# A new lane layout for the first attention, the router's small steps shared with GpSimd, and an order seven turns deep, in a decoder layer

## The edit

- Values of the first attention: `vp` holds for each pair of heads both halves of the 128 lanes, so that one matmul of Y contracts over 128 rows for two heads. Y is 32 matmuls of 128x32 weights instead of 64 of 64x32, and lies in one bank. V is made by 16 matmuls of 32 output rows instead of 2 of 128, and is moved by two copies instead of one.
- First scores: 32 matmuls of 128 columns instead of 16 of 256.
- Router: the sign of the logits is turned, and the exponential's bias takes the place of VectorE's subtraction. VectorE has 11 steps instead of 16. GpSimd has 7 new ones (`gshare0` to `gshare6`), among them both products of `gate`.
- All order lists are new. The lags go up to 6 instead of 4; the steady loop covers turns 1 to 25 instead of 1 to 27, and the lists that fill and drain are longer.

```diff
-GATE_STEPS = 16
-GEPS_STEP = 14
+GATE_STEPS = 11
+SHARE_STEPS = 7
...
-    ("Q2_3", "B6", 2), ("K", "B7", 4), ("Q", "B2", 4), ("S2_0", "P2", 2), ("AC0", "P3", 1),
...
+    ("Y", "B5", 5), ("V", "B4", 6), ("FF5", "B1", 0), ("Q", "B5", 6), ("V2_1", "B4", 3),
...
-FIRST_TURN, LAST_TURN = 1, NT - 5
+FIRST_TURN, LAST_TURN = 1, NT - 7
...
-        vp = sb("vp", [P, VALUE_PAD + NR * H * PART])
+        vp = sb("vp", [P, NB, PARTS, NZ * PITCH])
...
-        p1 = sb("p1", [P, NB, NR, NV, T])
+        p1 = sb("p1", [P, PARTS, NB, NZ, T])
...
-                for r in range(NR):
-                    last = mm(ps("V")[:, C * r:C * r + C], xT[:, P * r:P * r + P], w_attn_sb[:, 2 * C:3 * C])
+                w_v = w_attn_sb[:, 2 * C:3 * C].rearrange("p (g z n) -> p z g n", z=2, n=NZ * HD)
+                for b in range(NB):
+                    for z in range(2):
+                        for half in range(2):
+                            rows = 64 * z + 32 * half
+                            last = mm(ps("V")[rows:rows + 32, T * b:T * b + T], xT[:, T * b + 32 * half:T * b + 32 * half + 32], w_v[:, z])
...
-                for r in range(NR):
+                for b in range(NB):
                     for g in range(PARTS):
-                        for s in range(2):
-                            rows, b = slice(PART * g, PART * g + PART), 2 * r + s
-                            done = mm(ps(f"S1_{g}")[64 * s:64 * s + 64, NV * T * r:NV * T * r + NV * T], kT[rows, b], qm[rows, b].rearrange("p v t -> p (v t)"))
-                            if r == NR - 1 and s == 1:
+                        for z in range(2):
+                            rows = slice(PART * g, PART * g + PART)
+                            done = mm(ps(f"S1_{g}")[64 * z:64 * z + 64, NZ * T * b:NZ * T * b + NZ * T], kT[rows, b], qm[rows, b, NZ * z:NZ * z + NZ].rearrange("p v t -> p (v t)"))
...
-                for r in range(NR):
-                    for v in range(NV):
+                for b in range(NB):
+                    for v in range(NZ):
                         for g in range(PARTS):
-                            for s in range(2):
-                                keys, place = slice(64 * s, 64 * s + 64), VALUE_PAD + PART * (H * r + NV * g + v) - HD * v
-                                last = mm(ps("Y")[PART * g:PART * g + PART, 512 * s + T * r:512 * s + T * r + T], vp[keys, place:place + PART], p1[keys, g, r, v],
-                                          v == 0, v == NV - 1)
+                            last = mm(ps("Y")[PART * g:PART * g + PART, T * b:T * b + T], vp[:, b, g, PART * v:PART * v + PART], p1[:, g, b, v], v == 0, v == NZ - 1)
...
-                move("V", tile, vp[:, VALUE_PAD:].rearrange("p (n c) -> p n c", c=PART)[:, :, 0:HD], ps("V")[:, 0:NR * C].rearrange("p (n c) -> p n c", c=HD))
+                for z in range(2):
+                    rows = slice(64 * z, 64 * z + 64)
+                    last = copy(vp[rows].rearrange("p b g (v q) -> p (b g) v q", v=NZ)[:, :, :, NZ * HD * z:NZ * HD * z + HD],
+                                ps("V")[rows, 0:TOK].rearrange("p (n v c) -> p n v c", v=NZ, c=HD))
...
-                nc.scalar.activation(prob[:, :, 0:E], logit[:], ACT.Exp).then_inc(logit_exp_ready, 1)
+                for r in range(NR):
+                    last = nc.scalar.activation(prob[:, r, 0:E], logit[:, r], ACT.Exp, bias=less_peak[:, r:r + 1], scale=-1.0)
...
-                if k == 1:
-                    return V.tensor_tensor(logit[:], logit[:], by_row(lmax), ALU.subtract)
...
-                if k == 9:
-                    return V.scalar_tensor_tensor(tall[:], lsum[:], TOP_EPS, tsum[:], ALU.mult, ALU.add)
-                if k == 10:
-                    return V.scalar_tensor_tensor(gsum[:], tall[:], TOP_EPS, tsum[:], ALU.mult, ALU.max)
-                if k == 11:
-                    for job in ("FF3", "FF7"):
-                        wait_emptied(dve, job, tile - 1)
-                    return V.tensor_tensor(gate[:], prob[:, :, 0:E], left[:, :, 0:E], ALU.subtract)
...
-                if k == GEPS_STEP:
-                    wait(dve, base3_ready, NR * tile)
-                    return V.scalar_tensor_tensor(geps[:], tsum[:], TOP_EPS, tinv[:], ALU.mult, ALU.mult)
-                return V.tensor_tensor(gate[:], gate[:], by_row(ginv), ALU.mult)
...
+                    dve.wait_ge(share_steps, SHARE_STEPS * tile + 3)
+                    return V.tensor_reduce(gsum[:], either[:], AX.X, ALU.max)
+                return V.reciprocal(ginv[:], gsum[:])
...
+            def share_step(tile, k):
+                if k == 0:
+                    wait(pool, share_steps, SHARE_STEPS * tile)
+                    pool.wait_ge(gate_steps, GATE_STEPS * tile + 2)
+                    return G.tensor_tensor(scaled[:], lsum[:], top_eps[:], ALU.mult)
+                if k == 1:
+                    pool.wait_ge(gate_steps, GATE_STEPS * tile + 5)
+                    return G.tensor_tensor(tall[:], scaled[:], tsum, ALU.add)
+                if k == 2:
+                    return G.tensor_tensor(either[:, :, 0], tall[:], top_eps[:], ALU.mult)
+                if k == 3:
+                    pool.wait_ge(gate_steps, GATE_STEPS * tile + 8)
+                    for job in ("FF3", "FF7"):
+                        wait_emptied(pool, job, tile - 1)
+                    return G.tensor_tensor(gate[:], prob[:, :, 0:E], left[:, :, 0:E], ALU.subtract)
+                if k == 4:
+                    pool.wait_ge(gate_steps, GATE_STEPS * tile + 9)
+                    return G.tensor_tensor(scaled[:], tsum, tinv[:], ALU.mult)
+                if k == 5:
+                    wait(pool, base3_ready, NR * tile)
+                    return G.tensor_tensor(geps[:], scaled[:], top_eps[:], ALU.mult)
+                pool.wait_ge(gate_steps, GATE_STEPS * (tile + 1))
+                return G.tensor_tensor(gate[:], gate[:], ginv[:].unsqueeze(2).broadcast_to([P, NR, E]), ALU.mult)
```

More of the change, by code:

```diff
@@ L27 @@
 NV = PART // HD
-VALUE_PAD = PART - HD
+NZ = NV // 2
+PITCH = PART + HD
 DK = 64
@@ L71 @@
-        allow1@4 gate2@0 pieces0@4 gate3@0 row_inv0@2 gate4@0 p1_0@4 gate5@0 pieces1@4 gate6@0 p1_1@4 allow2@4
+        var3@-1 gate0@0 x1_lo@3 gate1@0 stats2@1 gate2@0 allow0@5 gate3@0 gate4@0 var2@1 pieces0@5 projected@4 gate5@0 p1_0@5
+        allow1@5 pieces1@5 gate6@0 p1_1@5 gate7@0 gate8@0 stats1@4 gate9@0 allow2@5 var1@4 gate10@0 pieces2@5 allow3@5 p1_2@5
+        pieces3@5 p1_3@5 weigh0@0 weigh1@0 row_max0@3 less_max0@3 row_max1@3 row_sum0@3 less_max1@3 row_inv0@3 weigh2@0 attended@2
+        row_sum1@3 weigh3@0 logits@1 stats3@0 row_inv1@3
@@ new lines @@
+        Q2_1@1 Q2_3@1 PT1b@0 Q2_2@1 PT1a@0 PT0b@0 Q@4 S2_0@1 AC0@0 S2_1@1 Y@3 V@4 AC1@0 V2_3@1 V2_1@1 V2_2@1 V2_0@1 S1_0@4 S1_1@4
+        S1_2@4 S1_3@4 WO0@0 WO1@0 K2_2@2 K@5 K2_0@2 K2_1@2 PR@3 X1T@2 K2_3@2 PT0a@1 Q2_0@2 Q2_2@2 PT0b@1 Q2_1@2 PT1a@1 Q2_3@2 V@5 Y@4
+        S2_0@2 Q@5 AC0@1 S2_1@2 V2_1@2 PT1b@1 V2_3@2 AC1@1 WO0@1 V2_2@2 S1_0@5 V2_0@2 S1_1@5 S1_2@5 S1_3@5 K2_2@3 K2_0@3 WO1@1 K2_1@3
+        PT0b@2 PR@4 X2T@0 K2_3@3 LG@0 X1T@3 PT0a@2 PT1a@2 PT1b@2 Q2_0@3 Q2_2@3 Q2_3@3 Q2_1@3 FF5@0 FF0@0 FF4@0 AC0@2 Q@6 FF1@0 AC1@2
@@ L96 @@
[L96 to L99, removed]
@@ L100 @@
-        norm2@0 queries@4 mPT1b@1 mY@3 exp0@2 mAC1@1 exp1@2 mV2_2@2 relu0@4 mX2T@0 square0@4 relu1@4 square1@4 relu2@4 logit_exp@0
-        mV2_3@2 square2@4 relu3@4
+        queries@0 kK@0 relu0@0 square0@0 relu1@0 square1@0 relu2@0 square2@0 relu3@0 square3@0 experts_hi@0 mV@0 heads_hi1@0
+        heads_hi2@0 kK@1 heads_hi0@0 mY@0 queries@1 mV@1 relu0@1 square0@1 relu1@1 square1@1 relu2@1 norm1@0 square2@1 relu3@1
+        square3@1 mK2_2@0 mK2_3@0 queries@2 kK@2 mY@1 mV@2 mK2_0@0 relu0@2 square0@2 x1_hi@0 relu1@2 mK2_1@0 relu2@2 square1@2
@@ new lines @@
+        mQ2_0@0 kK@3 square2@2 relu3@2 square3@2 mQ2_1@0 mQ2_2@0 mQ2_3@0 queries@3 mV2_2@0 exp0@0 mV@3 norm1@1 mY@2 exp1@0 mV2_3@0
+        mV2_1@0 relu0@3 relu1@3 square0@3 mV2_0@0 square1@3 mK2_2@1 x1_hi@1 relu2@3 mK2_0@1 square2@3 relu3@3 mQ2_0@1 mPT0a@0 mK2_1@1
+        square3@3 kK@4 mQ2_1@1 mQ2_3@1 mK2_3@1 mQ2_2@1 mPT1b@0 mPT0b@0 mPT1a@0 queries@4 mAC0@0 exp0@1 mV@4 mAC1@0 mV2_3@1 mY@3
+        mV2_1@1 mV2_2@1 exp1@1 mV2_0@1 relu0@4 square0@4 relu1@4 relu2@4 square1@4 square2@4 mK2_2@2 norm1@2 relu3@4 mK2_0@2 x1_hi@2
@@ new lines @@
+        kK@5 mK2_3@2 mQ2_0@2 square3@4 mPT0a@1 mQ2_1@2 mQ2_2@2 mPT1a@1 mQ2_3@2 mK2_1@2 mPT0b@1 mY@4 mV@5 queries@5 mAC0@1 exp0@2
+        mPT1b@1 mV2_1@2 mAC1@1 mV2_3@2 exp1@2 mV2_2@2 norm2@0 mV2_0@2 relu0@5 square0@5 relu1@5 square1@5 mK2_2@3 relu2@5 relu3@5
+        square2@5 mK2_0@3 mK2_1@3 mPT0b@2 mX2T@0 norm1@3 mK2_3@3 x1_hi@3 mPT0a@2 logit_exp@0 square3@5 mQ2_0@3 mPT1a@2 mQ2_2@3
+        mPT1b@2 mQ2_1@3 mQ2_3@3 base3@0 mAC0@2 mAC1@2 mV2_1@3 kK@6 mV2_2@3 queries@6 norm2@1 exp0@3 exp1@3 mY@5 mV@6 mX2T@1
@@ L108 @@
[L108 to L111, removed]
@@ L112 @@
-        allow2@4 gate6@0 stats1@3
```

(99 more changed lines are left out.)

104 lines of the change are left out of this document (40 added, 64 removed), and 16 rows, old and new, of the table JOBS.

## What the kernel has to compute

```python
x = layernorm(x + polymax_attention(x, W_attn, W_proj))     # 16 heads of 8, causal, T = 64
x = layernorm(x + cross_attention(x, ctx, WQ, WK, WV, WO) + bO)   # 16 heads of 64, softmax
x = layernorm(x + moe(x, router_w, router_b, expert_w))

# polymax: s > 0 -> (s^2 + 1) / 1000;  -100 <= s <= 0 -> (1 - s / 100) / 1000;  else 0
# moe:
logits = tokens @ router_w.T + router_b                     # 16 experts
probs = softmax(logits)
top_p = top_6(probs); top_p = top_p / (sum(top_p) + 1e-10)
gate = scatter(top_p)
acc = maximum(sum(gate), 1e-10)
out = sum_e(x @ expert_w[e] * gate[:, e]) / acc + 1e-10 * sum(top_p)
```

## Baseline

| | |
|---|---|
| median of 3 runs | 1055.31 us (1054.46 to 1058.92) |
| profiled execution, its own time | 1056.21 us |
| span of the profile | 1054.4 us |
| PE busy | 966.8 us, 92% |
| VectorE (DVE) busy | 945.4 us, 90% |
| ScalarE (ACT) busy | 747.5 us, 71% |
| GpSimd (POOL) busy | 394.7 us, 37% |
| mean granted TensorE clock | 0.986 |
| chain that ended last, by engine | PE 55%, issue 17%, DVE 17%, ACT 5% |

### One profiled run, no edit

One profiled execution on the slowest core, in us unless ns is written; L12 is line 12 of the kernel. 1 busy time (PEld: TensorE's weight loads), 2 busy tenths in 40 slices (PEclk: granted clock), 3 DMA queues, 4 the chain that ended last, 5 costly groups with the idle time before them and its releaser, 6 DMA issues.

```text
span 1054.4 us, 47071 instructions
## 1 busy us (share of the span) xinstructions
PE 966.8 (92%) x18264; PEld 853.8 (81%) x18264; DVE 945.4 (90%) x2984; ACT 747.5 (71%) x1542; POOL 394.7 (37%) x681
## 2 busy tenths in 40 slices
...
DMA packets 41868, 21.00 MB, mean 20 GB/s; under 512 B 18912, under 2 KB 40928, under 8 KB 41824
## 3 DMA queue, kind: packets, MB, share of 16 engines
...
## 4 chain that ended last, share of the span: by engine, by line
PE 55%; issue 17%; DVE 17%; ACT 5%; DVEq 2%; POOL 1%; SPq 1%; DMA 0%; ACTq 0%; POOLq 0%
PE ps L422 49%; PE ps L547 4%; DVE gate L906 3%; DVE allowed L818 2%; ACT oT L611 2%; ACT relu L638 2%; DVE sums L854 1%; DVE stats L771 1%; DVE ps L825 1%; DVE left L890 1%; PE ps L570 1%; DVE p L830 1%; DVE x1T_lo L786 1%; SPq L394 1%; DVEq L865 1%
## 5 line engine op out<-in xcount | busy, mean ns | idle before, releaser
L854 DVE SCALAR_TENSOR_TENSOR sums<-ps,gate,sums 128x128 f32<-128x128 f32 x896 | 237.1, 336 | 3.7 <-ACT x L726 3.0
L973 POOL TENSOR_TENSOR p<-p,rowinv 128x1024 f32<-128x1024 f32 x64 | 121.9, 1905 | 82.4 <-DVE rowinv L807 82.4
L611 ACT ACTIVATE q2T<-ps 128x512 f32<-128x512 f32 x128 | 76.3, 597 | 88.4 <-PE ps L422 87.8
L963 POOL TENSOR_TENSOR rstd<-mv,ln_eps_tile 128x2 f32<-128x2 f32 x96 | 18.9, 197 | 288.3 <-DVE mv L777 288.2
L422 PEld LDWEIGHTS ps<-wo_sb,oT 128*128 128x128 f32 x1024 | 119.3, 192 | 3.4 <-ACT oT L611 0.7
L422 PE MATMUL ps<-wo_sb,oT 128*128 128x128 f32 x1024 | 120.1, 275 | 0.3 <-ACT oT L611 0.3
L422 PE MATMUL ps<-ex_hi,x2T_hi 128*128 128x512 f32 x256 | 107.8, 421 | 4.8 <-DVE sums L854 3.1
L726 ACT ACTIVATE x<-residual,shift,rstd 128x128 f32<-128x128 f32 x192 | 84.1, 486 | 38.9 <-POOL shift L968 37.9
L793 DVE TENSOR_REDUCE rowmax<-ps 128x16 f32<-128x1024 f32 x64 | 77.5, 1211 | 30.1 <-PE ps L422 30.1
L422 PE MATMUL ps<-ex_lo,x2T_hi 128*128 128x512 f32 x256 | 101.9, 398 | 0.0
L422 PE MATMUL ps<-ex_hi,x2T_lo 128*128 128x512 f32 x256 | 101.4, 396 | 0.0
...
## 6 DMA issues: line engine op xcount, KB each, us to landing
...
```

The lines of the kernel that those rows point to most:

```text
L611: return nc.scalar.activation(dst, src, ACT.Copy, scale=scale, bias=bias)
L854: done = V.scalar_tensor_tensor(after, ps(f"FF{4 * r + q}")[:, C * e:C * e + C], gate[:, r, 4 * q + e:4 * q + e + 1], before, ALU.mult, AL ...
L973: G.tensor_tensor(weights, weights, rowinv[:, r].unsqueeze(2).broadcast_to([P, H, T]), ALU.mult).then_inc(p2_ready, 1)
```

## A guess before measuring

TensorE was taken to bound the turn once VectorE is relieved. Saving 0.4 us of work and 0.5 of waits a turn gives 29 us over 32 tiles, less 3 at the ends: 1029 us, between 1015 and 1045.

## Measured

Faster: a run takes 4.3% less time than it did.

Measured: 1010.87 us (median of 4 runs, 1009.73 to 1011.32) against 1054.96 us before; the ratio is 0.957, with a 95% interval of 0.955 to 0.960. The forecast was 1029 us, in a range of 1015 to 1045: the direction came out, the size did not.

What follows compares the result with a forecast made beforehand.

Steps and rivals of the forecast that it cites:

- VectorE bounds the turn together with TensorE before, and no longer after: Steady turn: both engines busy 97.5% before; VectorE then needs about 26.8 us a turn and only TensorE bounds it.
- The steady turn falls from 30.2 to 29.3 us: Steady stretch: 0.9 us a turn saved, from a turn of 30.19 us to a period of 29.3.
- 0.5 us of its waits: TensorE's idle time, steady turn: 0.5 of 0.78 us won, by the product gone ahead of x1T and the deeper order.
- the work term: TensorE's matmuls, steady turn: halving Y's saves 0 to 0.74 us, taken as 0.4 net of finer V and scores.
- The deeper pipeline gives back 3 us at its ends: Filling and draining the pipeline: the greater depth costs 3 us of the 29 us won over 32 tiles.
- The router frees 2.6 us of VectorE a turn, 1.34 of them the gate product: VectorE, each turn: gate product (1.34), sum into tall (0.71) and small operations go, one reduction comes; 2.6 us less, estimated.
- GpSimd has room for seven small steps: GpSimd, each turn: busy 12.3 us, so it can take on the seven small steps.
- The way to the slower side named in the forecast: Finer matmuls cancel Y's saving, ends idle some 25 us more, 0.5 us a turn won: near 1065 us; slower had 0.07.

## Looking back

### Why the direction was right and the size wrong

All the kernels side by side (turn from ScalarE's copy of x2T; ends = span less 32 turns; pauses = idle time of TensorE in which it waits for nothing that the profile shows, in the first 210 us and from 880 us on; cT_lo is the low part of the second attention's context, which GpSimd makes for TensorE):

| kernel | median us, ratio to before | turn us | ends us | pauses us |
|---|---|---|---|---|
| before | 1055 | 30.17 | 89 | 20.2 |
| before, transposes of the heads ahead of the second K | 1050, 0.995 | 30.16 | 83 | 20.4 |
| old order, new router, GpSimd steps ahead of cT_lo | 1063, 1.008 | 30.39 | 89 | 19.1 |
| old order, new layout | 1045, 0.990 | 30.24 | 76 | 10.0 |
| old order, layout and router, GpSimd steps ahead of cT_lo | 1061, 1.007 | 30.79 | 72 | 10.0 |
| old order, layout and router, GpSimd steps behind it | 1038, 0.983 | 29.94 | 78 | 11.0 |
| new order, new layout, old router | 1021, 0.968 | 29.50 | 75 | 9.0 |
| after: new order, layout and router | 1011, 0.957 | 29.29 | 72 | 8.6 |

**The main cause of the measured time is the new order of the steps.** With layout and router in both kernels, the new order took the time from 1038 to 1011 us, 27 of the 44 us; with the old router it took it from 1045 to 1021 us, 23 to 24. The layout alone was worth 10 us, and the router 7 in the old order (with its GpSimd steps well placed) and 10 to 11 in the new one. The new order is one change in these runs: its deeper lags, its sequence inside a turn and its lists at the two ends were not tried apart, but for one position in the first list (below). The granted TensorE clock, 0.986 before and after, has no part in it.

The "ends" of the table are good to some 5 us. The two kernels that differ only in the place of three GpSimd steps have 72 and 78 us of them, because only the 27 turns of the steady loop got longer, and 32 are taken off. By the turns of the loop alone, 27 before and 25 after, the whole change won 22 to 24 us in its turns and 21 to 23 at its ends.

**"VectorE bounds the turn together with TensorE before, and no longer after" fits the runs.** The layout alone left the turn where it was (30.24 against 30.17 us) with VectorE still 97.5% busy, and TensorE still waited for VectorE's low part of x1T, 3.5 us of 300 (5.9 before). With the router too, the turn fell to 29.94, VectorE's share to 91%, and that wait was gone. But 1.7 us a turn of VectorE's busy time before were no work of its own (the gate product, below).

**"The steady turn falls from 30.2 to 29.3 us" was right in its sum (29.29), and in part by luck.** It was put together from 0.4 us saved in TensorE's work (Y, net of the finer V and scores) and 0.5 us of its waits. By the profile's books the split looks right: booked idle time fell from 0.78 to 0.14 us a turn, busy time from 29.4 to 29.15. But the work term was mis-sized. From start to start, Y saves 0.38 us in the layout alone, the scores cost 0.09 and V 0.13, so 0.16 us net and not 0.4. And the waits did not turn into a shorter turn by themselves: in the old order both changes of the work took booked idle time from 0.78 to 0.32, and the turn fell by only 0.23 us (30.17 to 29.94), because TensorE's booked busy time rose to 29.6 us with less work in it. The other 0.65 us came with the new order, which the forecast had as a help to the waits alone: 0.18 from booked idle time, the rest from time that counts as busy. The starts of matmuls show where. What changes from one job to another take beyond the pace inside a job fell from 1.7 to 0.8 us a turn, and inside the jobs 0.3 were lost. One such change, from the last Q matmul to the second attention's scores, took 0.34 us beyond the pace in the old order; in the new one the scores follow another job and take 0.09. Whether TensorE waits for something in these changes, or whether some changes cost time by themselves, no run shows.

**"The deeper pipeline gives back 3 us at its ends" is the step that failed.** The ends were to cost 3 us more. They became 16 to 17 us shorter by the count of 32 turns (89 to 72) and 21 to 23 by that of the loop's turns, and this is what the forecast of 1029 us missed. Two causes are shown:

- The layout. It alone made the kernel 10 us faster without a shorter turn. In the first and last tiles TensorE pauses with nothing to wait for that the profile shows, mostly amid runs of tiny matmuls: 20.2 us in all before, 10.0 with the layout alone, and 8.6 after. All three kernels with the old layout have 19 to 20 us of such pauses, all five with the new layout 9 to 11, whatever their order. Y's matmuls are halved in it, and the pauses ahead of Y's matmuls fell from 9.1 to 1.3 us; V and the scores have more matmuls. The three were not tried apart.
- One position in the first list. Before, TensorE stood 9.9 us in front of the second tile's K matmuls, waiting for the low part of its input xT, while the head weights' transposes stood behind them. With the transposes ahead, and only ScalarE's list matched to that, the kernel took 5 us less (0.995, 0.993 to 0.997).

The two do not simply add (6 and 13 us of ends, against 16 to 17). The forecast took the depth as the thing that sets the ends. The rows say otherwise: with the depth of before, the layout and one position in a list each made them shorter. What the greater depth costs or gives back by itself no run shows.

**"The router frees 2.6 us of VectorE a turn, 1.34 of them the gate product" was true of the old order only.** There the product stands beside a GpSimd instruction that reads SBUF, and ends 0.04 us after it. In the new order the same product on VectorE took 0.19 us, with no GpSimd instruction beside it, and the sum into tall 0.16 instead of 0.71. So 1.7 of the 2.6 us were a clash that the order alone ends. VectorE's busy time is 28.3 us a turn in the new order with the old router and 27.6 with the new one (26.8 was forecast), and the router's share of the turn is small there: 29.50 to 29.29 us.

**"GpSimd has room for seven small steps" was right on its load and silent on their place.** GpSimd is busy 136.55 us of 300 in the steady stretch after. But in the old order, with layout and router new and three of those steps, 0.2 us each, ahead of the low part of cT, the kernel took 1061 us; with them behind it, 1038. In the slower one GpSimd's cT steps closed a loop with TensorE, which waited for them 0.6 us in every turn. So the same work in the old lists was a loss of 0.7% by the place of three steps. The way to the slower side named in the forecast, ends 25 us longer, did not come in any of these kernels.

What stays open is what TensorE waits for in its pauses at the ends. The page of the profile before shows a queue of kind "instruction" with 32 transfers and 0.52 MB, 16 KB each, and the pauses stand where TensorE gets through its instructions fastest: 64 matmul records of the second scores run in 1.16 us. Before, pauses of over 0.2 us come only up to 182 us and from 961 us on. Those are the turns ahead of the loop, the loop's first pass, which begins at 158 us, and the turns behind it. In all later passes there are only pauses of 0.18 us ahead of the second scores, 0.9 us in 300. This fits a delay in the supply of instructions, but no run tested it, and the number of transfers alone does not set the pauses: the kernel after has 41 transfers and 0.67 MB, with 8.6 us of pauses. The Trainium skill, Runtime: NRT & Kernel Launch, section "Instruction fetch mechanics", says that instructions come in blocks of 16 KiB through the sequencer's own queue, the next while the current one runs, mostly hidden; the size of the blocks agrees with that queue's transfers, and whether the 20 us are the part that is not hidden no run here shows.
